# Output accumulators that begin as x / gb instead of zero, in an adaLN attention and mixture-of-experts kernel

## The diff under test

Each bank begins as x / gb, written by VectorE, and the output is gb times the bank. The reciprocal of gb_all (128x1024) and the starts of banks 0 to 2 stand in VectorE's queue in group 0, behind the w_slot reduction and ahead of the first product of the hidden rows; the start of bank 3 stands at the same place in group 1. The zero matmul of bank 3 is gone, those of banks 0 to 2 stay and now signal. TensorE waits for the starts before the first add-back. At the end VectorE makes one multiplication for each batch straight into x_s; the sums are gone.

```diff
--- before.py
+++ after.py
@@ -41,7 +41,6 @@
 CHUNK = 1024
 CH_K, CH_V, CH_Q, CH_O = 0, 2, [1, 3, 4, 5], [6, 7, 8, 9]
 CHUNKS = 10
-POOL_OUT = [0, 2]
 LOW_POOL = 4
 
 
@@ -192,7 +191,7 @@
         tg_s = tail_s[:, 5 * SEQ:6 * SEQ]
         tmp_s = tail_s[:, 6 * SEQ:8 * SEQ].rearrange("p (t d) -> p t d", t=BT)
 
-        out_tmp = tail_s[:].rearrange("p (b t d) -> p b t d", b=BATCH, t=BT)
+        gb_inv = tail_s[:, 0:BATCH * D].rearrange("p (b d) -> p b d", b=BATCH)
         gb_prev = sb("gb_prev", [P, D])
         cand = [sb(f"cand{i}", [EXPERTS, CAP + SEQ]) for i in range(2)]
         ct_s = sb("ct_s", [P, DC, BATCH])
@@ -267,8 +266,9 @@
             sem("gt_full"), sem("hb_ready"), sem("gu_full"), sem("eg_x_ready"), sem("hid_ready"))
         ht_full, hid_t_ready, y_full, hi_ready, lo_ready = (sem("ht_full"), sem("hid_t_ready"), sem("y_full"),
                                                             sem("hi_ready"), sem("lo_ready"))
-        w_ready, place_ready, back_done, exp_step, acc_done, out_scaled = (
-            sem("w_ready"), sem("place_ready"), sem("back_done"), sem("exp_step"), sem("acc_done"), sem("out_scaled"))
+        w_ready, place_ready, back_done, exp_step, acc_done, acc_started = (
+            sem("w_ready"), sem("place_ready"), sem("back_done"), sem("exp_step"), sem("acc_done"), sem("acc_started"))
+        inv_ready, acc_clear = sem("inv_ready"), sem("acc_clear")
         out_ready = [sem(f"out_ready{b}") for b in range(BATCH)]
 
         dve_passed, pe_passed, pool_passed = sem("dve_passed"), sem("pe_passed"), sem("pool_passed")
@@ -518,12 +518,6 @@
                 nc.gpsimd.indirect_dma_start(
                     rows_s[:, g % ROW_BUFS, :], None, rows_d, bass.IndirectOffsetOnAxis(tok_i[:, g:g + 1], axis=0),
                     bounds_check=T - 1, oob_is_err=False).then_inc(rows_in[g % ROW_BUFS], 16)
-
-
-            for b in POOL_OUT:
-                pool.wait_ge(out_scaled, b + 1)
-                tiles = x_s[:, BT * b:BT * b + BT, :]
-                nc.gpsimd.tensor_tensor(tiles, tiles, out_tmp[:, b], ALU.add).then_inc(out_ready[b], 1)
 
 
         @block.scalar
@@ -1149,7 +1143,12 @@
             tail.shared_out()
             dve.wait_ge(in_iota, 16)
 
-            def group_step(g, u, rows=True, ends=True, count=None):
+            def start_acc(b):
+
+                V.tensor_tensor(acc[b][:].rearrange("p (t d) -> p t d", t=BT), x_s[:, BT * b:BT * b + BT, :],
+                                gb_inv[:, b, :].unsqueeze(1).to_broadcast([P, BT, D]), ALU.mult).then_inc(acc_started, 1)
+
+            def group_step(g, u, rows=True, ends=True, count=None, starts=()):
                 ex = Steps(dve, exp_step, EXP_STEPS * g)
                 if rows:
 
@@ -1159,6 +1158,14 @@
                     ex.wait()
                     need(dve, hi_ready, g - 1)
                     V.tensor_reduce(w_slot[:, v:v + 1], w_tmp, AX_X, ALU.add).then_inc(w_ready, 1)
+                    for b in starts:
+                        if b == 0:
+                            dve.wait_ge(in_gb, 16 * BATCH)
+                            dve.wait_ge(post_done, BATCH)
+                            V.reciprocal(gb_inv, gb_all).then_inc(inv_ready, 1)
+                            dve.wait_ge(inv_ready, 1)
+                            dve.wait_ge(acc_clear, BATCH - 1)
+                        start_acc(b)
                     dve.wait_ge(eg_x_ready, g + 1)
                     ex.done(V.scalar_tensor_tensor(tg_x, eg_x, 1.0, gu_bank[:, 0:INTER], ALU.add, ALU.mult))
                     ex.wait()
@@ -1177,7 +1184,7 @@
                                            ALU.mult, ALU.subtract).then_inc(lo_ready, 1)
 
             for u in range(PEELED):
-                group_step(u, u, ends=u > 0, count=gathered(u))
+                group_step(u, u, ends=u > 0, count=gathered(u), starts=((0, 1, 2), (3,), (), ())[u])
             with dve.Fori(0, ROUNDS) as k:
                 for i in range(RING):
                     u = (PEELED + i) % RING
@@ -1185,26 +1192,11 @@
             group_step(GROUPS, GROUPS % RING, rows=False)
 
 
-            dve.wait_ge(in_gb, 16 * BATCH)
-            dve.wait_ge(post_done, BATCH)
-
-            def scale_out(b):
+            for b in range(BATCH):
                 dve.wait_ge(acc_done, b + 1)
-                V.tensor_tensor(out_tmp[:, b], acc[b][:].rearrange("p (t d) -> p t d", t=BT),
+                V.tensor_tensor(x_s[:, BT * b:BT * b + BT, :], acc[b][:].rearrange("p (t d) -> p t d", t=BT),
                                 gb_all[:, b, :].unsqueeze(1).to_broadcast([P, BT, D]), ALU.mult)\
-                 .then_inc(out_scaled, 1)
-
-            def sum_out(b):
-                dve.wait_ge(out_scaled, b + 1)
-                tiles = x_s[:, BT * b:BT * b + BT, :]
-                V.tensor_tensor(tiles, tiles, out_tmp[:, b], ALU.add).then_inc(out_ready[b], 1)
-
-            scale_out(0)
-            scale_out(1)
-            scale_out(2)
-            sum_out(1)
-            scale_out(3)
-            sum_out(3)
+                 .then_inc(out_ready[b], 1)
 
 
         @block.tensor
@@ -1479,7 +1471,7 @@
 
             def zero(a):
 
-                mm(acc[a][:], zero_s[:, 0:P], zero_s[:], start=True, stop=True, skip_group_check=True)
+                return mm(acc[a][:], zero_s[:, 0:P], zero_s[:], start=True, stop=True, skip_group_check=True)
 
 
             pe.wait_ge(*work_release(BATCH - 1, WORK_USES - 2))
@@ -1492,7 +1484,7 @@
                          work_release(BATCH - 1, WORK_USES - 4)]
             for a, last_use in enumerate(last_uses):
                 pe.wait_ge(*last_use)
-                zero(a)
+                zero(a).then_inc(acc_clear, 1)
             tail.rows_t()
             pe.wait_ge(*work_release(BATCH - 1, WORK_USES - 3))
             pe.wait_ge(end_free, 1)
@@ -1592,9 +1584,9 @@
             for u in range(PEELED):
                 if u == 1:
 
-                    pe.wait_ge(down_scaled, 1)
-                    zero(3)
                     pe.wait_ge(post_free, post_base(BATCH - 1) + len(AT_END))
+                if u == 3:
+                    pe.wait_ge(acc_started, BATCH)
                 group_step(u, u, ends=u > 0, back=u > 2, count=gathered(u), fills=fill(u), ended=fill_down(u - 1))
             with pe.Fori(0, ROUNDS) as k:
                 for i in range(RING):
```

## The program it belongs to

```python
x = L0_attn_x                      # (4, 256, 256)
mod = (silu(c) @ wmod).reshape(4, 6, 1, 256)
sa, ca, ga, sb, cb, gb = (mod[:, i] for i in range(6))
ga = (2 * (ga >= 0) - 1) * max(abs(ga), 0.25)
gb = (2 * (gb >= 0) - 1) * max(abs(gb), 0.25)
x = x + ga * attention(layernorm(x) * (1 + ca) + sa)   # 16 heads, 4 KV heads, window 128
h = layernorm(x) * (1 + cb) + sb
# ffn: 64 experts, top 6, at most 32 rows each, inner width 176, float32,
#      plus a shared expert of width 352
x = x + gb * (moe(h) + shared(h))
```

## The kernel as it stood

| what | before |
|---|---|
| median of 3 runs | 401.62 us (400.23 to 402.53) |
| the profiled execution's own time | 403.4 us |
| its span | 401.6 us |
| TensorE busy | 361.3 us, 90% |
| VectorE busy | 279.1 us, 69% |
| GpSimd busy | 166.8 us, 42% |
| TensorE busy from 312.0 to 315.7 | 1.88 us, clock 1.00 |
| TensorE busy from 315.7 to 319.0 | 2.60 us, clock 0.52 |
| TensorE busy from 325.0 to 345.0 | 20.00 us, clock 1.00 |
| VectorE minimum, tok_f, 128x16 (L1143) | 175 ns |
| VectorE bank times gb, 128x512 (L1193) | 684 ns |

### Its profile

How to read it: one execution, slowest core, us unless ns; L and a number is a source line. 1 busy time by engine, 2 the same in 40 slices (tenths; PEclk the granted TensorE clock), 3 DMA queues, 4 the chain that set the end, 5 groups by cost and what they waited for, 6 DMA issues and landing times.

```text
span 401.6 us, 7617 instructions
## 1 busy us (share of the span) xinstructions
PE 361.3 (90%) x2611; PEld 297.5 (74%) x2629; DVE 279.1 (69%) x582; ACT 194.5 (48%) x560; POOL 166.8 (42%) x140
## 2 busy tenths in 40 slices
PE   4579998898899999989999999799998699999994
PEld 4467677787878889987798998798876356666664
DVE  2969878987986776698767679877678444443345
ACT  2356866725567553466754437765311133333330
POOL 2945883505575240666724147752200721110002
PEclk9989999999999999999999999899999899999999
DMA  7990001000000001000000100197779499999943
GB/s 237 389 345 9 1 2 54 2 0 2 2 2 33 2 2 53 0 0 33 0 0 0 52 2 1 38 374 271 269 243 326 115 399 359 354 350 354 355 141 104
DMA packets 20626, 52.90 MB, mean 132 GB/s; under 512 B 2836, under 2 KB 9588, under 8 KB 20600
## 3 DMA queue, kind: packets, MB, share of 16 engines
q1 hardware_dynamic: 19560, 49.61, 35.3%
q0 software_dynamic: 768, 2.62, 2.0%
q10 hardware_dynamic: 272, 0.33, 0.2%
HBM read 50.18 MB, written 2.38 MB: 131 GB/s over the span
## 4 chain that ended last, share of the span: by engine, by line
PE 52%; DVE 24%; issue 10%; ACT 5%; DMA 4%; POOL 3%; DVEq 0%; SPq 0%; POOLq 0%; ACTq 0%
PE bank L1328 9%; PE bank L1525 7%; PE bank L1313 6%; PE bank L1566 6%; PE bank L1258 5%; PE bank L1286 3%; DVE nmax L818 3%; ACT area L563 3%; PE bank L1302 2%; PE bank L1580 2%; DVE area L805 2%; DMA rows_d<-row_s 2%; PE bank L1576 2%; PE bank L1268 2%; PE bank L1347 2%
## 5 line engine op out<-in xcount | busy, mean ns | idle before, releaser
L454 POOL TENSOR_TENSOR rotation<-rotation 128x512 f32<-128x512 f32 x40 | 55.9, 1402 | 63.5 <-ACT rotation L540 63.4
L1258 PE MATMUL bank<-h_cur,weights 128*128 128x256 f32 x480 | 69.7, 301 | 8.5 <-DVE h_cur L757 4.6
L1258 PEld LDWEIGHTS bank<-h_cur,weights 128*128 128x128 f32 x480 | 63.8, 203 | 14.0 <-DVE h_cur L757 5.0
L563 ACT ACTIVATE area<-bank,nmax 128x128 f32<-128x128 f32 (+1 forms) x128 | 52.3, 422 | 33.1 <-DVE nmax L818 33.0
L466 POOL TENSOR_TENSOR area<-area,rinv 128x512 f32<-128x512 f32 x32 | 36.7, 1168 | 44.8 <-DVE rinv L824 44.8
L1328 PE MATMUL bank<-weights,split_s 128*128 128x256 f32 x384 | 50.3, 286 | 1.5 <-DVE split_s L846 1.3
L1328 PEld LDWEIGHTS bank<-weights,split_s 128*128 128x128 f32 x384 | 47.3, 191 | 3.3 <-issue 2.6
L539 ACT ACTIVATE rotation<-bank 64x512 f32<-64x512 f32 x40 | 23.8, 595 | 41.9 <-DVE area L805 41.5
L1313 PE MATMUL bank<-mixing 128*128 128x512 f32 x144 | 37.3, 403 | 0.3 <-DVE mixing L840 0.3
L818 DVE TENSOR_REDUCE nmax<-bank 128x2 f32<-128x512 f32 (+1 forms) x48 | 31.9, 678 | 6.6 <-PE bank L1286 6.6
L518 POOL DMA_INDIRECT area<-rows_d,tok_i x16 | 16.4, 1023 | 45.9 <-DVE w_slot L1161 28.0
(11 more groups left out here) (154 smaller groups left out, 630.8 us busy)
## 6 DMA issues: line engine op xcount, KB each, us to landing
slots<-in_w_gate SPq DMA_DIRECT2D x11, 704.0 KB, 9.7
slots<-in_w_up SPq DMA_DIRECT2D x11, 704.0 KB, 12.4
slots<-in_w_down_a SPq DMA_DIRECT2D x11, 512.0 KB, 11.3
slots<-in_w_down_b SPq DMA_DIRECT2D x22, 96.0 KB, 12.5
rotation<-in_w_gate SPq DMA_DIRECT2D x3, 704.0 KB, 10.7
rotation<-in_w_up SPq DMA_DIRECT2D x3, 704.0 KB, 12.9
slots<-in_wq SPq DMA_DIRECT2D x4, 512.0 KB, 10.1
slots<-in_wo SPq DMA_DIRECT2D x4, 512.0 KB, 10.6
```

Of the source, the lines that this page charges most:

```text
L454: nc.gpsimd.tensor_tensor(swap_s[:, r % 2], swap_s[:, r % 2], sin.unsqueeze(1).to_broadcast([P, 2, SEQ]), ALU.mult).then_inc(sin_done, 1)
L563: last = nc.scalar.activation(dst[:, g % 2, h, :], scores[:, n * w:(n + 1) * w], ACT.Exp, bias=nmax[:, g % 2, col:col + 1], accum_out=psum ...
L1258: last = mm(dst[:, i * SEQ:(i + 1) * SEQ], by_feature(k)[:, u, c, h * HD:(h + 1) * HD], h_cur[:, v, c, :], start=(c == u == v == 0), stop= ...
```

## Timing with the edit

Change in run time: +1.3%.

| | before | after |
|---|---|---|
| median | 401.15 us (400.23 to 402.53, 6 runs) | 407.01 us (406.09 to 408.6, 6 runs) |
| the profiled execution's own time | 403.4 us | 408.6 us |
| its span | 401.6 us | 406.8 us |

The ratio after to before is 1.0134, with a 95% interval of 1.0109 to 1.0158: the change makes the kernel 5.4 us slower (1.34% of 401.15 us; the two medians lie 5.86 us apart). Both profiled executions are at the slow end of their kernels (408.6 us is the longest of six, 403.4 us is above all six of before), so their pieces are compared with each other rather than with the medians; they lie 5.2 us apart.

The account below looks back on a forecast made before the run. VectorE was taken to set the time at the end, and its late group 0 queue to delay TensorE: 401.6 + 5.5 + 1.3 - 1.6 = 406.8 us. Predicted 407.0 us, range 404.0 to 409.5.

Parts of the forecast that it names:

- The price of the reciprocal: VectorE's queue in group 0: 1,024 elements estimated at about 7.0 us, from 6.7 ns an element in small reciprocals.
- The first product 5.5 us late: Group 0's product on VectorE: queue free at 324.7 instead of the product starting at 319.19, about 5.5 us late.
- Late work goes to the end whole: TensorE waits for group 0's hidden tile and is never idle from 325 on, so the whole delay reaches the end.
- TensorE's clock, 1.3 us: After TensorE's longer idle, 16 products run at low clock, 2.58 us against 1.39 us, costing about 1.3 us.
- The end gains 1.6 us: Kernel's end: four VectorE multiplications of about 0.63 us end near 397.1, where x_s was ready at 398.76; gains about 1.6 us.
- Three starts beside the reciprocal, and the fourth for free: VectorE in group 0: three starts of 0.68 us, 2.05 us, beside the reciprocal; the fourth, 0.68 us, fits group 1's idle.
- The gap of 3.5 us: VectorE's queue in group 0 before the change, between w_slot done at 315.69 and the product at 319.19.

Follow-up runs that it names:

- the 22 extra matmuls: The changed kernel with 22 zero matmuls put in TensorE's wait ahead of group 0's hidden-row transposes; 407.67 us, ratio to before 1.0125 (1.0062 to 1.0189).

## Afterwards

### Why the prediction was right, with two of its terms off

The main cause of the slowdown is the reciprocal of 128x1024 on VectorE, 6.55 us, in the queue ahead of group 0's first product. Without it (the banks started from x times gb) the changed kernel took 400.98 us, a ratio to before of 0.9982 (0.9953 to 1.0012); put alone into the kernel before, it gave 1.0167 (1.0101 to 1.0232); with 512 instead of 1,024 elements the ratio fell from 1.0134 to 1.0057 (1.0031 to 1.0084). That last difference, 0.77% or 3.1 us, agrees with the 3.20 us that the reciprocal got shorter.

- **The price of the reciprocal, 7.0 us from the slope of two small ones (154 ns for 2 elements, 194 ns for 8): right, 0.45 us too long.** It took 6,552 ns, and 3,353 ns for 512 elements, so 6.25 ns an element above some 154 ns. The slope of 6.7 ns came from only 40 ns of difference: that it came so close was partly luck, for another reciprocal of 8 elements in the same trace took 203 ns, by which the estimate would have been 8.5 us. The row of a multiplication of the same width, 684 ns for 512 elements, would have given 1.3 us and the wrong sign for the forecast. The Trainium skill, "VectorE: DVE Perf Modes", section "First, the fixed hardware budget", says that the reciprocal is an iterative divide with a repeat count of 8. The trace agrees in kind: 3,353 ns for 512 elements is 4.9 times the 684 ns of a multiplication. The page gives no time an element; if each repeat were a cycle at the 0.96 GHz of its section "Specifications", an estimate from the page would be 8.5 us, and the measured 6.55 us decides.
- **The first product 5.5 us late: 4.5 us in the two traces.** It moved from 319.19 to 323.72. Of the 1.0 us too much, 0.45 us is the shorter reciprocal and 0.15 us the three starts (1.90 against 2.05 us); the rest is that the reciprocal began at 315.32 and not at 315.69, in an execution whose first rows were gathered 0.5 us earlier (311.47 against 312.00). Counted from the row transposes of group 0 to its first product, the delay is 5.1 us (9.01 against 3.90).
- **Late work goes to the end whole, since TensorE is never idle from 325 on: right.** From group 2's products to the last add-backs TensorE took 68.57 us in the kernel before and in the changed one, and the same within 0.02 us in five of six variants traced; in the sixth, the change without the reciprocal, it once waited 1.0 us for weights.
- **TensorE's clock, 1.3 us: the mechanism was right, the term too small; it was 2.28 us.** TensorE was idle for 5.85 us, the granted clock was 0.50 from 319 to 325, the lower of its two levels (1.2 GHz of 2.4), and the work from 324.5 to 329.5 still ran slowly. The forecast counted the 16 gate and up products alone (2.58 against 1.39 us); both sets of down products (1.08 against 0.61, 1.07 against 0.64 us) and the transposes were slow as well, so that from the start of group 0's first product to that of group 2's products there were 6.67 us against 4.39. With 32 extra matmuls of zero put into TensorE's wait, the profiled execution had the products at 1.39 us and this stretch back at 4.39 us, as before the change: in that execution the idle time was the cause. In the times that gain did not show (ratio 1.0170, 1.0120 to 1.0219), and why is open. The Trainium skill, "TensorE: Matmul & The Clock Gate", section "What's actually happening", says that the throttled state is the default and activity releases it. These traces agree as far as they go: the clock was 0.50 behind the wait and 1.00 again from 332, once TensorE had been at work; no run here shows which state is the default.
- **The end gains 1.6 us: right.** From the last block of add-backs to the end there were 9.45 us before and 7.84 us after. With the new end put alone into the kernel before, the trace gave 7.88 us, and the time a ratio of 0.9975 (0.9948 to 1.0002), so the times alone leave the gain just short of shown.
- **Three starts beside the reciprocal, and the fourth for free: right, with less room than thought.** The gap of 3.5 us that the forecast read was one in which group 0's products ran at the low clock. In executions where they ran at full clock the gap was 2.1 us (2.09 us of idle ahead of the product with the new end alone). The three starts take 1.90 us and just fit: without the reciprocal, the product came 2.72 us behind the transposes with and without them. The fourth start took 0.69 us in the changed kernel, and VectorE was idle for 2.80 us behind it before group 1's first product.

The sum of the traces closes: the first rows 0.58 us earlier, the product 5.11 us later from there, 2.28 us of low clock, 0.00 in the loop, 1.61 us less at the end make 5.2 us, the difference of the spans (406.8 - 401.6). That is the prediction's 401.6 + 5.5 + 1.3 - 1.6 with one error of 1.0 us up and one of 1.0 us down: that the forecast, 407.0 us, met the median of 407.01 us so closely was luck. So was its base: 401.6 us is the span of the profiled execution, whose own time was 403.4 us, and it happens to lie near the median of 401.15 us.

### What to carry to other kernels

An operation that is new in a wide form is priced from its own small rows at two sizes, not from the row of another operation of that width; the further apart the two sizes, the safer the slope. Idle time of an engine beside the critical path holds only what fits into it at its shortest (2.1 us here, not the 3.5 us of one trace); what does not fit is paid in full, and here again in TensorE's clock (1.4 to 2.5 us lost behind waits of 3.4 to 5.9 us). An inverse of few values may be cheaper before they are spread: gb has 4 x 256, and was inverted here in its copy on 128 partitions. Neither that nor another place in VectorE's queue for the reciprocal was tried.

### What the runs showed of the hardware

- VectorE's reciprocal took about 154 ns and 6.25 ns for each element of a partition (3,353 ns at 512, 6,552 ns at 1,024, float32), against 684 ns for a 512-element multiplication.
- After a TensorE wait of 3.91 us the following products ran as slowly, and for as long, as after one of 5.85 us: 2.51 and 2.28 us were lost (6.90 and 6.67 against 4.39 us). After one of 3.4 us behind the 22 extra matmuls, 1.39 us was lost. Each figure is from one traced execution. A shorter wait did not give a matching gain in the clock's part.
- VectorE wrote start values other than zero into the PSUM banks, and the later matmuls added to them; the writes took 0.69 us each (128x512), the same as its additions from SBUF to SBUF (0.69 us).
